# Two attention layers over sixteen graphs: stacks in five copies a head, moved projections, and slot tables of their own for the first three bodies

### Which function is being tuned?

```python
h = jnp.maximum(_layernorm(x, axis=-1), 0.0)
x = x + _L0_gnn_ref(h, adj, ...)   # softmax(where(adj, q k^T * scale, neg)) @ v, then @ Wo + bo
h = jnp.maximum(_layernorm(x, axis=-1), 0.0)
x = x + _L1_gnn_ref(h, adj, ...)
# in _L1_gnn_ref, for each of 8 heads:
m = embs @ map_w.T + map_b
n = sem / norm                                        # sem: m by heads of 32
cos_adj = (einsum('bhsd,bhtd->bhst', n, n) > 0.1)
scores = where(sm, NEG, (m q_w^T + q_b)(m k_w^T + k_b)^T / sqrt(32))
adj = cos_adj * softmax(scores)
out = relu((adj @ sem_h) @ gcn_W.T / (adj.sum(-1) + 1))
```

### Which lines change?

Three things. The two tensors `stationary` and `moving` become one, `stacks`, with four kinds side by side, written by three copies of 256 KB and two of 128 KB a head where eight of 128 KB were; the matmuls read the same values. In the steady table the second-half q1, k1, n_turn move from slots 37 to 39 to 31 to 33, the next graph's h0_turn, q0, k0 move up too, and some masks and the bias addition move down. Bodies -2, -1 and 0 get tables of 12, 16 and 34 slots, with a unit in each slot as long as there are units.

```diff
+HEAD_SLOTS = {-2: 12, -1: 2 * STEPS, 0: 34}
...
-    ("q1", 0, 1, 37), ("k1", 0, 1, 38), ("n_turn", 0, 1, 39), ("h0_turn", 2, 0, 40), ("h0_turn", 2, 1, 42),
-    ("out_proj", 1, 0, 43), ("q0", 2, 0, 45), ("k0", 2, 0, 46),
+    ("q1", 0, 1, 31), ("k1", 0, 1, 32), ("n_turn", 0, 1, 33), ("h0_turn", 2, 0, 36), ("h0_turn", 2, 1, 37),
+    ("q0", 2, 0, 40), ("out_proj", 1, 0, 43), ("k0", 2, 0, 45),
...
-    ("add_bo", 1, 0, 33),
+    ("add_bo", 1, 0, 41),
     ("factors", -1, 0, 27),
-    ("ln0_stats", 2, 0, 30), ("ln0_apply", 2, 0, 30), ("ln0_stats", 2, 1, 32), ("ln0_apply", 2, 1, 32),
+    ("ln0_stats", 2, 0, 25), ("ln0_apply", 2, 0, 25), ("ln0_stats", 2, 1, 28), ("ln0_apply", 2, 1, 28),
     ("mask0", 2, 0, 27), ("mask1", 0, 0, 31), ("mask0", 2, 1, 34), ("mask1", 0, 1, 36),
-    ("mask0", 2, 2, 41), ("mask1", 0, 2, 44),
+    ("mask0", 2, 2, 42), ("mask1", 0, 2, 46),
...
-SPLITS_AT = ((0, 42), (1, 42), (2, 43))
-FOLD_AT = (("fold", FOLD_GCN, 24), ("fold_bias", FOLD_GCN_B, 26), ("fold", FOLD_Q, 28), ("fold", FOLD_K, 32),
-           ("fold_bias", FOLD_QK_B, 36))
-SPLIT_MAP_AT = 22
+HEAD_FILLS = {
+    -2: (("h0_turn", 0, 0, 4), ("h0_turn", 0, 1, 5), ("q0", 0, 0, 7), ("k0", 0, 0, 8), ("q0", 0, 1, 9), ("k0", 0, 1, 10)),
+    -1: (("v0", 0, 0, 3), ("v0", 0, 1, 4), ("h0_turn", 1, 0, 9), ("h0_turn", 1, 1, 10), ("q0", 1, 0, 13), ("k0", 1, 0, 14)),
+    0: (("q0", 1, 1, 1), ("k0", 1, 1, 2), ("out_proj", 0, 0, 3), ("out_proj", 0, 1, 6), ("v0", 1, 0, 6), ("v0", 1, 1, 7),
+        ("fold", 0, FOLD_GCN, 8), ("fold_bias", 0, FOLD_GCN_B, 8), ("fold", 0, FOLD_Q, 9), ("fold", 0, FOLD_K, 10),
+        ("fold_bias", 0, FOLD_QK_B, 10), ("h1_turn", 0, 0, 12), ("h1_turn", 0, 1, 12),
+        ("mv", 0, 0, 14), ("mv", 0, 1, 15), ("mv", 0, 2, 16), ("mv", 0, 3, 17), ("q1", 0, 0, 18), ("k1", 0, 0, 19),
+        ("out_proj", 1, 0, 21), ("n_turn", 0, 0, 23), ("q1", 0, 1, 24), ("k1", 0, 1, 25), ("n_turn", 0, 1, 26),
+        ("h0_turn", 2, 0, 28), ("h0_turn", 2, 1, 29), ("q0", 2, 0, 31), ("k0", 2, 0, 32)),
+}
+HEAD_STEPS = {
...
+}
...
+        self.first, total = {}, 0
+        for k in self.bodies:
+            self.first[k] = total
+            total += HEAD_SLOTS.get(k, N_SLOTS)
...
-            for s in range(N_SLOTS):
+            for s in range(HEAD_SLOTS.get(k, N_SLOTS)):
                 step, p = divmod(s, len(PATTERN))
                 kind, j = PATTERN[p]
-                g = k + 1 if kind == "X" else k - 1
-                if 0 <= g < graphs:
+                if k in HEAD_SLOTS:
+                    step, j = divmod(s, 2)
+                    kind = "X" if step < STEPS else None
+                g = k - 1 if kind == "Y" else k + 1
+                if kind and 0 <= g < graphs:
...
-    STACK_DMAS = 2 * 4
+    STACK_DMAS = 5
...
-        stationary = sb("stationary", [P, DC, HC1, 2, tokens], F32R)
-        moving = sb("moving", [P, DC, HC1, 2, tokens], F32R)
+        stacks = sb("stacks", [P, DC, HC1, 4, tokens], F32R)
+        STACK_Q, STACK_NS, STACK_NM, STACK_K = range(4)
...
-                    for dst, first, rows in ((stationary, 0, (0, 0, 1, 1)), (moving, 1, (0, 1, 0, 1))):
-                        for r, which in enumerate(rows):
-                            sp.dma_start(dst[r:P:4, c, j, :, :].bitcast(F32),
-                                         parts[j:P:HC1, which, first:first + 2, :]).then_inc(stacked[c][j], DMA)
+                    for r, (stat, mov) in enumerate(((0, 0), (0, 1), (1, 1))):
+
+                        src = parts[j:P:HC1, stat, 0:2, :]
+                        row, kind = src.ap[0][0], 3 * tokens
+                        src = bass.AP(src.tensor, src.offset, [[row, D1], [(mov - stat) * kind + tokens, 2], [1, 2 * tokens]])
+                        sp.dma_start(stacks[r:P:4, c, j, :, :].bitcast(F32).rearrange("p (s w) n -> p s (w n)", s=2),
+                                     src).then_inc(stacked[c][j], DMA)
+                    sp.dma_start(stacks[3:P:4, c, j, 0:2, :].bitcast(F32), parts[j:P:HC1, 1, 0:2, :]).then_inc(stacked[c][j], DMA)
+                    sp.dma_start(stacks[3:P:4, c, j, 2:4, :].bitcast(F32), parts[j:P:HC1, 0, 1:3, :]).then_inc(stacked[c][j], DMA)
...
-                    nc.tensor.matmul(banks[0][:, :], stationary[:, u.chunk, u.j, 0, q], moving[:, u.chunk, u.j, 1, :],
+                    nc.tensor.matmul(banks[0][:, :], stacks[:, u.chunk, u.j, STACK_Q, q], stacks[:, u.chunk, u.j, STACK_K, :],
                                      start=True, stop=True).then_inc(scores_ready, 1)
...
-                nc.tensor.matmul(dst[:, :], stationary[:, u.chunk, u.j, 1, u.tile * P:(u.tile + 1) * P],
-                                 moving[:, u.chunk, u.j, 0, :], start=True, stop=True).then_inc(cos_ready, 1)
+                nc.tensor.matmul(dst[:, :], stacks[:, u.chunk, u.j, STACK_NS, u.tile * P:(u.tile + 1) * P],
+                                 stacks[:, u.chunk, u.j, STACK_NM, :], start=True, stop=True).then_inc(cos_ready, 1)
```

More of the change, by code:

```diff
@@ L60 @@
 SPLITS = 4
-SPLITS_AT = ((0, 42), (1, 42), (2, 43))
-FOLD_AT = (("fold", FOLD_GCN, 24), ("fold_bias", FOLD_GCN_B, 26), ("fold", FOLD_Q, 28), ("fold", FOLD_K, 32),
-           ("fold_bias", FOLD_QK_B, 36))
-SPLIT_MAP_AT = 22
+HEAD_FILLS = {
[3 rows of a table added]
+        ("fold", 0, FOLD_GCN, 8), ("fold_bias", 0, FOLD_GCN_B, 8), ("fold", 0, FOLD_Q, 9), ("fold", 0, FOLD_K, 10),
[5 more added lines that the diff above has]
+HEAD_STEPS = {
[7 rows of a table added]
+        ("m_square", 0, 0, 14), ("m_square", 0, 1, 15), ("m_sums", 0, 0, 16), ("m_norms", 0, 0, 16), ("n_scale", 0, 0, 17),
+        ("m_square", 0, 2, 16), ("m_square", 0, 3, 18), ("m_sums", 0, 1, 18), ("m_norms", 0, 1, 18), ("n_scale", 0, 1, 19),
[3 rows of a table added]
+}
 EMPTIES = {"v0": "act", "pv": "act", "out_proj": "dve", "mv": "dve", "finish": "dve", "fold_bias": "dve"}
@@ L87, in __init__ @@
         self.bodies = range(-2, graphs + 2)
-        self.base = self.bodies[0] * N_SLOTS
-        total = len(self.bodies) * N_SLOTS
+        self.first, total = {}, 0
+        for k in self.bodies:
+            self.first[k] = total
+            total += HEAD_SLOTS.get(k, N_SLOTS)
         self.units, self.unit_at, self.of = [], [None] * total, {}
+        self.fills = [[] for _ in range(total)]
+        self.steps = [[] for _ in range(total)]
         counts = {"X": 0, "Y": 0}
+        ended = {}
         for k in self.bodies:
-            for s in range(N_SLOTS):
+            for s in range(HEAD_SLOTS.get(k, N_SLOTS)):
                 step, p = divmod(s, len(PATTERN))
                 kind, j = PATTERN[p]
-                g = k + 1 if kind == "X" else k - 1
-                if 0 <= g < graphs:
+                if k in HEAD_SLOTS:
[3 more added lines that the diff above has]
+                if kind and 0 <= g < graphs:
                     u = Unit(kind, g, step, j, len(self.units), counts[kind])
@@ L102, in __init__ @@
                     self.of[kind, g, step, j] = u
-        self.fills = [[] for _ in range(total)]
-        self.steps = [[] for _ in range(total)]
+                    ended[k, step] = self.slot(k, s)
         for k in self.bodies:
[L107 to L112, removed]
-            for step in range(STEPS):
[L114 to L124, removed]
+            if k in HEAD_SLOTS:
+                for task, g, part, s in HEAD_FILLS[k]:
+                    self.fills[self.slot(k, s)].append((task, g, part))
+                for task, g, part, s in HEAD_STEPS[k]:
+                    self.steps[self.slot(k, s)].append((task, g, part))
+            else:
+                for task, ahead, part, s in FILLS:
+                    if 0 <= k + ahead < graphs:
+                        self.fills[self.slot(k, s)].append((task, k + ahead, part))
+                for task, ahead, part, s in STEPS_AT:
+                    if 0 <= k + ahead < graphs:
+                        self.steps[self.slot(k, s)].append((task, k + ahead, part))
+            for step in range(STEPS):
+                if (k, step) in ended:
+                    self.fills[ended[k, step] + LAG_PV].append(("pv", k, step))
         self.by_bank = [t for here in self.fills for t in here]
@@ L150, in slot @@
     def slot(self, k, s):
-        return k * N_SLOTS + s - self.base
+        return self.first[k] + s
     def lagged(self, a, lag):
```

### Where does the old version spend its time?

The page is one execution under the profiler, slowest core; times in us unless marked ns, Lnnn a source line. Parts: engine busy times, 40 slices in busy tenths (PEclk is TensorE's granted clock), DMA queues, the critical chain, the costliest instruction groups (busy, mean ns, idle before and its releaser), DMA issues.

```text
span 1716.9 us, 40136 instructions
## 1 busy us (share of the span) xinstructions
PE 1525.9 (89%) x13612; PEld 1192.6 (69%) x13612; DVE 1069.7 (62%) x3383; ACT 1181.5 (69%) x2776; POOL 989.9 (58%) x1278
## 2 busy tenths in 40 slices
PE   4776989899998989999898999989899998988877
PEld 3554768677776767777686777767677776866655
DVE  1322566756667675666767566676756667676667
ACT  2443677777777777777777777777777777776666
POOL 5676566575656657565665756566575656653410
PEclk9897999999999999999999999999999999999989
DMA  4003222223233222323322232322323232222231
GB/s 123 2 25 135 87 112 111 94 87 105 99 136 112 108 94 86 110 100 136 112 107 95 88 108 99 137 111 101 99 88 109 99 136 112 105 83 106 91 128 57
DMA packets 95096, 173.04 MB, mean 101 GB/s; under 512 B 18608, under 2 KB 62128, under 8 KB 94896
## 3 DMA queue, kind: packets, MB, share of 16 engines
q1 hardware_dynamic: 94896, 170.49, 27.3%
HBM read 27.81 MB, written 8.39 MB: 21 GB/s over the span
## 4 chain that ended last, share of the span: by engine, by line
PE 58%; POOL 13%; issue 9%; SPq 8%; ACT 6%; DVE 4%; DMA 1%; POOLq 0%; DVEq 0%; ACTq 0%
PE work L399 15%; PE turn L379 13%; SPq L315 8%; PE work L457 6%; PE work L451 5%; PE score L420 5%; PE score L413 5%; PE score L425 4%; PE work L535 3%; ACT prob L697 3%; POOL parts L811 2%; PE work L379 2%; ACT prob_t L706 2%; POOL parts L809 2%; DVE prob L590 2%
## 5 line engine op out<-in xcount | busy, mean ns | idle before, releaser
L578 DVE CUSTOM_DVE_ANT_0 prob<-score,mask_sb 128x512 f32<-128x512 f32 x768 | 523.3, 684 | 306.8 <-PE score L420 223.3
L697 ACT ACTIVATE prob<-prob,row_min 128x512 f32<-128x512 f32 x768 | 558.8, 728 | 170.8 <-DVE row_min L578 170.5
L706 ACT COPY prob_t<-turn 128x512 f32<-128x512 f32 x768 | 445.8, 581 | 235.2 <-PE turn L379 232.7
L379 PE MATMUL turn<-ident,prob 128*128 128x128 f32 x3072 | 475.4, 278 | 42.0 <-POOL prob L856 35.4
L379 PEld LDWEIGHTS turn<-ident,prob 128*128 128x128 f32 x3072 | 369.9, 141 | 169.5 <-POOL prob L856 50.0
L590 DVE SCALAR_TENSOR_TENSOR prob<-score,prob 128x512 f32<-128x512 f32 x512 | 350.7, 688 | 153.8 <-PE score L425 136.7
L856 POOL TENSOR_SCALAR prob<-prob,inv 128x512 f32<-128x512 f32 x256 | 176.1, 692 | 192.9 <-DVE inv L586 185.3
L420 PE MATMUL score<-moving,stationary 128*128 128x512 f32 x512 | 227.8, 446 | 20.6 <-DVE row_min L578 16.7
L425 PE MATMUL score<-moving,stationary 128*128 128x512 f32 x512 | 230.3, 454 | 0.0
L451 PE MATMUL work<-prob_t,v_sb 128*64 128x128 f32 x2048 | 143.8, 282 | 42.0 <-ACT prob_t L706 35.5
L413 PE MATMUL score<-k_parts,q_parts 64*128 64x512 f32 x1024 | 155.8, 422 | 17.4 <-DVE prob L590 15.1
(11 more groups left out here) (94 smaller groups left out, 2223.6 us busy)
## 6 DMA issues: line engine op xcount, KB each, us to landing
stationary<-parts SPq DMA_DIRECT2D x512, 128.0 KB, 2.1
moving<-parts SPq DMA_DIRECT2D x512, 128.0 KB, 2.1
tok<-x_dram SPq DMA_DIRECT2D x16, 512.0 KB, 3.7
adj_raw<-adj_dram SPq DMA_DIRECT2D x32, 256.0 KB, 4.5
x_kept<-x_dram SPq DMA_DIRECT2D x16, 512.0 KB, 4.0
out_dram<-x_kept SPq DMA_DIRECT2D x16, 512.0 KB, 3.2
tok_v<-wq_dram SPq DMA_DIRECT2D x1, 256.0 KB, 4.5
tok_v<-wk_dram SPq DMA_DIRECT2D x1, 256.0 KB, 4.7
```

The lines of the kernel that those rows point to most:

```text
L379: return nc.tensor.transpose(dst, src, ident[:, :])
L578: nc.vector.tensor_tensor_reduce(out=prob[:, r, :], in0=score_bank[plan.score_ring[u.n] % SCORE_BANKS][:, :], in1=(mask0, mask1)[layer][:, ...
L697: nc.scalar.activation(prob[:, r, :], prob[:, r, :], ACT.Exp, bias=row_min[:, r:r + 1], scale=-1.0, accum_out=total).then_inc(exped, 1)
L706: nc.scalar.copy(prob_t[:, u.n % TURN_RING].rearrange("p c q -> p (c q)"), turn_bank[u.n % 2][:, :]).then_inc(turn_copied, 1)
```

### How fast was the old version?

| | |
|---|---|
| time, median of 3 runs | 1730.55 us (1728.81 to 1732.59) |
| profiled execution | 1718.7 us, span 1716.9 us |
| PE busy | 1525.9 us, 89% |
| ACT / DVE / POOL busy | 69% / 62% / 58% |
| chain that ended last | PE 58%, POOL 13%, issue 9%, SPq 8% (line 315, the stack copies) |
| stack copies | 1024 of 128 KB |
| line 809, cast into `parts` | 58.6 us busy, 130.4 us idle before it, of which 70.5 us for the stack copies |

### What happened to the run time?

Slower: a run takes 2.6% more time than it did.

The changed kernel takes 1775.02 us (1774.78 to 1775.98) against 1729.68 us beside it: 1.0263 of the time before, 95% interval 1.0245 to 1.0281. It is 45 us slower where 48 us faster was forecast.

The account below looks back on a forecast made before the run. Waits on TensorE bound the first 200 us, with copy issue pacing the stacks; TensorE's own work bounds steady bodies, busy 93 of 100 us. Gains 7 + 20 + 21 = 48 us: 1730.55 to 1683 us, range 1655 to 1712.

Parts of the forecast that it names:

- Copies paced by issue: Stack copies in body 0: issue sets the pace, so 20 copies take about 13 us, 7 us less.
- Steady bodies: Second-half projections move into the stretch where TensorE idles: 1.5 us a body won, 21 us over 14 bodies.
- Beginning: First 200 us: dense slots overlap X units better, removing 20 us of the other 55 us of waits.
- The stated way to be slower: 256 KB copies take twice as long, GpSimd waits 10 us a body, TensorE 4 us more: 1765 us; slower 0.05.

### Why was the prediction wrong?

The main cause of the measured +2.6%: the second-half q1, k1 and n_turn were moved from slots 37 to 39 to slots 31 to 33, where GpSimd cannot yet write their parts, because the first half's copies into the stacks still read that buffer. GpSimd's wait for the copies grew from 4.2 to 8.1 us a body in the mean, and reached TensorE through ScalarE's two stage buffers: from 300 to 1600 us ScalarE waited 42.9 us for a free one where it had waited 3.4 us. With TensorE's old table of projections put back in the changed kernel it took 1688.2 us, 2.1% less than before instead of 2.6% more. With these three projections moved alone, the kernel before went to 1950.9 us, and with them and the five copies to 1835.4 us against 1703.5 us for the five copies alone. A landing 7 us later, by eight copies instead of five, made each body 6.9 us longer.

**Copies paced by issue: right, and worth more than was counted.** The forecast was 13 us for twenty copies, 7 us less than before, counted once, at the beginning; 13.0 us was measured. Five copies a head alone take 1.3% off (1703.5 us). Between the profiled executions that is 15.5 us: the 7 us at the beginning are there (the first result is stored 7.2 us earlier), 6 us come from twelve periods of 0.5 us, and 2.4 us from the end. A period gains so little because most of the 4.2 us that GpSimd waited was off TensorE's path. The Trainium skill, "DMA: Bandwidth & Descriptors", section "Issuing engines are not separate DMA queues", calls the sequencer's time to start a transfer usually small beside the transfer. Here the traces differ from it: the queue took 0.64 us a copy, for 128 KB and for 256 KB alike, where a copy lands 2.1 to 2.5 us after its issue, and set the pace of the whole stack.

**Steady bodies: the step that failed.** It was said that the projections come six slots (12 us) earlier while their copies land only 7 us earlier, "so GpSimd still waits a few us there", and then a gain of 1.5 us a body was counted. The arithmetic already held the loss. The old wait was 4.2 us; 12 us earlier against 7 us sooner makes about 9 us, and 8.1 us was measured. What was missing is the price of those microseconds: in one body before, a wait of 4.2 us went with 0.46 us of waiting for a buffer on ScalarE and 1.07 us on TensorE's product with the values; in one body after, a wait of 7.8 us went with 3.27 us on ScalarE and 4.30 us on TensorE, and 1.6 us more because the next 48 products ran at the lower clock. The first few were covered by the work queued on ScalarE and TensorE; the rest were not. The period went up by 4.4 us instead of down by 1.5 us, and twelve of them are 53 us of the 56 us between the two profiled executions. Against the changed kernel with the old table of projections, whose period is 98.8 us, the moved projections cost 5.9 us a body.

The traces also show how much room there was. With the five copies and the old slots, in one body of that kernel, the last copy was issued by 536.20 us and GpSimd took up q1 at 541.70 us, when ScalarE had just staged it. With 1.6 us from the end of the issue to the landing, as in the places where GpSimd waited, the copies were some 4 us early (an estimate). That is about two slots of 2 us, and six were taken. A smaller move was not tried.

**Beginning: the term of 20 us that came to nothing.** Dense slots in the first three bodies were to take away a good third of the waits left there. With the whole steady table put back, the changed kernel with the new beginning took 1701.6 us and the one without it 1703.5 us, intervals overlapping. The dense slots did what was said: TensorE was busy 101 of the first 134 us instead of 87. But the beginning ends when the first stacks have landed, and these wait for the chain from graph 0's attention through its projection, norm, mapping and n_turn. Its copies started at 137.7 us with the dense slots and at 136.9 us without. Work taken out of the wait left the wait empty: between 134 and 157 us TensorE was busy 5.4 us instead of 15.2 us, and its clock fell to 0.59 there instead of 0.81, so that the work behind it, from 157 to 200 us, ran at 0.82 instead of 1.00.

**The other moves helped.** The layer norm, mask and bias steps at their new slots gave 13 us in the changed kernel with the old table of projections (1688.2 against 1701.6 us). With the projections early, the full change was 60 us faster than the kernel with only the five copies and the early projections (1775.0 against 1835.4 us). The trace shows the bias addition (2.34 us on GpSimd) and a layer norm there between the wait and the next scaling; TensorE's waits for that scaling, from 300 to 1600 us, are 43.7 us without the moved steps and 5.4 us in the full change. The rest of the 60 us is not assigned, as the next graph's projections, the masks and the beginning differ too.

**The stated way to be slower** (GpSimd waiting 10 us a body, 4 us of it on TensorE, 1765 us) came near the measured time, but by luck: it needed copies of 256 KB to take twice as long, and they did not. The early slots were enough. Its own case was priced too low: with copies of 20 us a step that comes 12 us earlier waits 4 + 12 = 16 us by the prediction's own subtraction, not 10, and the kernel before with eight copies and the early slots waited 11.6 us and took 1950.9 us.

What stays open: what the early slots would be worth if the parts had a second buffer and no wait at all. That was not tried.

### What carries over to other kernels?

When a step that waits for a transfer moves up in an in-order schedule, subtract: how much earlier it comes, less how much earlier the transfer lands, plus the wait that it had, and look how much of the wait lies behind the moment when the step's other input is there. Then follow that wait through every engine that holds a buffer behind it; a wait that was mostly hidden at 4 us cost nearly its whole growth beyond that here. Filling an earlier gap gained nothing here, because the chain that releases the next stage did not get shorter: the work left a hole, and the clock fell in it.

### What did the runs show of the hardware that was not expected?

Copies between 32 partitions on each side were paced by the issuing queue at 0.64 us each, whether they carried 128 KB or 256 KB: the same 4 MB went in 13.0 us instead of 20.2 us, about 320 GB/s over the time of issue instead of 207, and the median time from issue to landing rose only from 2.1 us for a copy of 128 KB to 2.5 us for one of 256 KB. And after TensorE had stood still for 4.3 us (555.90 to 560.20 us), the next 16 products took 1.91 us instead of 1.09 us, with a granted clock of 0.53 from 560.20 to 562.00 us; after a wait of 1.07 us, in the kernel before, they took 1.09 us.
